# An attention step in a new order on every engine: maxima in two halves, exponentials in 12 buffers, value products in one burst

## The chip, the cores and the metric

The kernel runs on one core of a Trainium2 chip. The metric is the time of one execution on the device in microseconds (us). The names of the engines in the profile are PE (TensorE, its weight loads apart as PEld), DVE (VectorE), ACT (ScalarE), POOL (GpSimd) and SP (SyncE, which here only issues DMAs).

## What is computed

A cross-attention layer and a mixture-of-experts layer, for 32 batches of 112 rows of 256 numbers against a context of 375 rows, in float32:

```python
q, k, v = (split_heads(a @ W.T + b) for a, W, b in ((layernorm(x), Wq, bq), (ctx, Wk, bk), (ctx, Wv, bv)))  # 16 heads of 16
scores = jnp.where(mask == 0, NEG_INF, jnp.einsum('bhqd,bhkd->bhqk', q, k) * scale)
x = x + merge_heads(jax.nn.softmax(scores, -1) @ v) @ Wo.T + bo
flat = layernorm(x).reshape(-1, 256)
topk_vals, topk_idx = jax.lax.top_k(flat @ router_w.T + router_b, 2)       # 8 experts, 2 of them taken
out = sum(cw[e][:, None] * (gelu(flat @ w1[e].T + b1[e]) @ w2[e].T + b2[e]) for e in range(8))
x = x + layernorm(out + flat) * ln_w + ln_b
```

## The kernel before

Four blocks run one after the other: attention, routing, experts, combination. The change is in the first, `attention_block`, which takes the first 680 us or so. Each engine has its program, and they meet at semaphores. Every engine runs its own instructions in order.

The block is a software pipeline over the 32 batches. In step i, TensorE projects the queries and keys of batch i + 1 (jobs xT, Q, K0, K1), forms the scores of batch i for their maxima (`find_max`, 16 heads, sa banks, 3 of them) and its values (V01, V2), forms the transposed scores of batch i - 1 (`attend_scores`, 12 slots n = 0 to 11, sb banks, 2 of them) and multiplies their exponentials by the values (`attend_values`, 4 groups of 3 slots), and does the output projection of batch i - 2 (OT, AT, WO). The second normalisation (X2) and the router's logits (LG) follow in steps i + 3 and i + 4. Small products take turns in two PSUM banks, pj.

Float32 is split into two float16 halves: q into qh and ql, k into kh and kl. They go out to DRAM (`spill`, six DMAs) and come back in another layout (`stack`, six DMAs, three for heads 0 to 7 and three for 8 to 15). VectorE finds the maxima of a head (the largest group of its instructions, `sa<-sa,mask_add`). When all 16 are there, TensorE transposes them (MT), ScalarE negates them into `neg_top` and issues their DMA into row 96 of `stack`, and the next step's score products subtract them. ScalarE takes the exponentials into `pt`, 6 buffers. POOL makes qm, qh and ql out of qf, which ScalarE makes out of the product Q.

Beside this the weights of the experts are split: each step loads a piece of 512 KB (`w_in`), ScalarE writes its high halves (`w1h`, `w_out`), VectorE the low ones, and SyncE stores one of them.

SyncE issues all DMAs of the loop but one, in the order in which its program is written; a semaphore that has not come holds all behind it.

Of the kernel before, what the change touches and what calls it, by code (L numbers as in the profile page):

```python
# [27 lines left out]
ALU = mybir.AluOpType  # L28
# [16 lines left out]
NA, NS = 3, 2  # L45
RING = 2 * CH
# [16 lines left out]
def split_steps(eng, step):  # L63

    def edge(i):
        step(i, i % 2, i + 1 < B, 0 <= i < B, 1 <= i <= B, 2 <= i <= B + 1, i >= 3, i + 2 < B, i + 3 < B)
    for i in (-1, 0, 1, 2, 3, 4):
        edge(i)
    pairs = (B - 3 - 5) // 2
    with eng.Fori(0, pairs) as j:  # L70
        for u in range(2):
            step(j * 2 + (5 + u), 1 - u, True, True, True, True, True, True, True)
    for i in range(5 + 2 * pairs, B + 3):
        edge(i)
# [8 lines left out]
def attention_block(nc, sems, ctx, t, keep_all, rows, w2_halves):  # L83
# [20 lines left out]
    bq_par = sb("bq_par", [P, HALVES, 2], F32)  # L104
# [19 lines left out]
    qf = sb("qf", [P, HALVES, 2, S], F32)  # L124
# [12 lines left out]
    neg_top = sb("neg_top", [PAIRS, 2 * S], F16)  # L137

    mask_t = sb("mask_t", [KC, CH, S], BF16)
    pt = sb("pt", [P, RING, HG * S], F32)  # L140
# [5 lines left out]
    stats2 = sb("stats2", [S, 6], F32)  # L146
    stats_now = sb("stats_now", [S, 6], F32)
# [41 lines left out]
    pj = [ps(f"pj{k}", [P, 512], F32) for k in range(2)]  # L189

    JOBS = ["xT", "OT", "Q", "K0", "K1", "AT", "V01", "V2", "MT", "WO"]
    bank = {job: pj[n % 2] for n, job in enumerate(JOBS)}


    turned2 = sa[0][:, 0:HALVES * S]
    logits_out = sa[1][0:S, 0:E]
    WO_AT, X2_AT, LG_AT = 10, 11, 9
    JOB_AT = {"xT": 0, "OT": 0, "Q": 2, "K0": 3, "K1": 4, "AT": 5, "V01": 6, "V2": 7, "MT": 9, "WO": WO_AT}

# [12 lines left out]
    done = {job: sem("pe_" + job) for job in JOBS + ["X2", "LG"]}  # L212
# [10 lines left out]
    top_out = sem("top_out")  # L223
    top_in, unit_set = sem("top_in"), sem("unit_set")
# [6 lines left out]
    st_taken, varied, rooted, refined = sem("st_taken"), sem("varied"), sem("rooted"), sem("refined")  # L231
# [3 lines left out]
    w_hi, w_lo = sem("w_hi"), sem("w_lo")  # L235
# [21 lines left out]
    def _(sp):  # L257
# [10 lines left out]
        sp.dma_start(X[:, first:B, :], x_rows[:, first:B, :]).then_inc(loaded["x"], 16)  # L268
        for dst, src in ((wo, t["wo"]), (bv[:], t["bv"]), (bo_row[:], t["bo"]), (rw32[:], t["router_w"]),
                         (rb[:], t["router_b"].to_broadcast([S, E]))):  # L270
            sp.dma_start(dst, src).then_inc(loaded["wo"], 16)
        sp.dma_start(keep_all["fixed"][:], t["fixed"]).then_inc(loaded["fixed"], 16)

        def step(i, u, project, find, attend, output, norm, split_next, load_next):

            if load_next:
                reached(sp, ct_hi, i + 2)
                reached(sp, ct_lo, i + 2)
                sp.wait_ge(loaded["x"], 16)
                sp.dma_start(ct[:, 1 - u, :], t["ctxT"][i + 3]).then_inc(ct_in[1 - u], 16)  # L280
            if attend:

                sp.wait_ge(loaded["x"], 16)
                sp.wait_ge(w_hi, i)
                sp.wait_ge(w_lo, i)
                sp.dma_start(w2_halves[i - 1], w2_out[:]).then_inc(w_stored, 16)
            if find:

                sp.dma_start(w_in[:], t["w12"][i]).then_inc(w_loaded, 16)
            if project:  # L290
                w = 1 - u

# [6 lines left out]
                sp.wait_ge(q_lo, i + 2)  # L299
                sp.dma_start(spill[w, 2, :, :, T:ROW], ql[:, w]).then_inc(spilled[w], 16)  # L300
# [4 lines left out]
                if attend:  # L305
                    sp.wait_ge(b_scored[SLOTS // 2 - 1], i)
# [5 lines left out]
                for k in range(HALVES):  # L312
                    if attend and k == 1:
                        sp.wait_ge(b_scored[SLOTS - 1], i)
                    for r in range(3):
                        sp.dma_start(stack[32 * r:32 * r + 32, w, PAIRS // 2 * k:PAIRS // 2 * (k + 1), :],
                                     spill_read[w][r][k]).then_inc(stacked[k][w], 16)

            if norm:

                w = 1 - u
                sp.wait_ge(loaded["x"], 16)
                sp.wait_ge(n_made, i - 2)
                sp.dma_start(row_tiles[i - 3], xn2[:, w, :]).then_inc(n_stored[w], 16)
# [9 lines left out]
    def _(pool):  # L334
# [26 lines left out]
        def step(i, u, project, find, attend, output, norm, split_next, load_next):  # L361
            if project:
                w = 1 - u

                pool.wait_ge(q_biased, i + 2)
                reached(pool, q_lo, i + 1)
                f, fn, g = "p a r s -> p (a r s)", "p a n -> p (a n)", "p a r s -> p (a r) s"
                keep4 = keep[:].unsqueeze(1).to_broadcast([P, 4, S])
                nc.gpsimd.tensor_tensor(qm[:].rearrange(g), qf[:].rearrange(g), keep4,
                                        ALU.mult).then_inc(q_kept, 1)  # L370
                if not isinstance(i, int) or i >= 1:
                    pool.wait_ge(spilled[w], in_spill(i - 1, w))
                nc.gpsimd.tensor_tensor(qh[:, w].rearrange("p a (r s) -> p (a r) s", r=2), qf[:].rearrange(g), keep4,
                                        ALU.mult).then_inc(q_hi, 1)
# [1289 lines left out]
```

## Time and profile before

| | |
|---|---|
| median of three runs | 1214.33 us (1210.85 to 1215.4) |
| the profiled execution | 1213.23 us, its span 1211.3 us |
| TensorE busy | 1014.7 us (84%) |
| VectorE busy | 855.1 us (71%) |
| ScalarE busy | 549.4 us (45%) |
| POOL busy | 431.8 us (36%) |

The times are those of the whole kernel; attention is a little over half of it. Busy shares average over four blocks with different limits, and a busy TensorE is not one at its peak. The rows below are read per stage.

### The profile page before, as it was taken

How to read it: one execution, taken by the hardware profiler on the slowest of the kernel's cores; microseconds unless marked ns; L12 is line 12 of the kernel's file. 1: busy time of each engine (PE TensorE's matmuls, PEld its weight loads, DVE VectorE, ACT ScalarE, POOL GpSimd, SP SyncE). 2: the span in 40 equal slices, each digit the busy share in tenths (PEclk: the TensorE clock that was granted, in tenths of full speed). 3: DMA queues.
4: the chain of work that ended last, by engine and by line, in shares of the span. 5: the costliest groups of instructions: out<-in, count | busy, mean ns of one | idle time of the engine just before them, and what ended most of it. 6: DMA issues, size and time to landing. Idle time of an engine off the chain costs nothing. (4 is left out here: it accounts for less than half of the span.)

```text
span 1211.3 us, 32661 instructions
## 1 busy us (share of the span) xinstructions
PE 1014.7 (84%) x10534; PEld 798.9 (66%) x10535; DVE 855.1 (71%) x2534; ACT 549.4 (45%) x1241; POOL 431.8 (36%) x428
## 2 busy tenths in 40 slices
PE   1589999999999999999999315999999999999371
PEld 1356666666766666666766214888888888888351
DVE  5687777778777877777786694666666666666268
ACT  1256666666666666666665102333333333333143
POOL 4332323232332323233230043344444444442165
PEclk9689999999999999999999656999999999999786
DMA  9644656565555555655552422111111111120494
GB/s 214 157 140 138 174 157 169 155 172 155 166 166 161 169 148 172 165 159 166 161 149 78 172 118 86 37 52 52 43 43 52 52 43 43 52 50 30 113 252 144
DMA packets 131273, 149.17 MB, mean 123 GB/s; under 512 B 37324, under 2 KB 117016, under 8 KB 130072
## 3 DMA queue, kind: packets, MB, share of 16 engines
q1 hardware_dynamic: 123992, 130.06, 38.8%
q0 software_dynamic: 6720, 18.36, 4.9%
q8 instruction: 28, 0.46, 0.2%
q10 hardware_dynamic: 512, 0.12, 0.1%
q14 instruction: 21, 0.17, 0.0%
HBM read 94.03 MB, written 54.35 MB: 122 GB/s over the span
## 5 line engine op out<-in xcount | busy, mean ns | idle before, releaser
L579 DVE CUSTOM_DVE_ANT_0 sa<-sa,mask_add 112x375 f32<-112x375 f32 x512 | 270.8, 569 | 33.6 <-PE sa L755 33.2
L423 ACT ACTIVATE pt<-sb 125x448 f32<-125x448 f32 x384 | 208.8, 545 | 122.8 <-PE sb L771 95.7
L1294 ACT ACTIVATE g<-hb,b 128x256 f32<-128x256 f32 x280 | 117.3, 470 | 269.2 <-PE hb L1258 269.2
L755 PE MATMUL sa<-stack 96*112 96x375 f16 x512 | 159.7, 345 | 45.7 <-DVE top L579 23.7
L1324 DVE CAST hh<-g 128x512 f16<-128x512 f32 x140 | 69.4, 496 | 122.6 <-ACT g L1294 122.6
L1256 PE MATMUL hb<-xt,w1h 128*128 128x256 f16 x560 | 153.7, 274 | 1.7 <-DVE xt L1317 1.7
L1257 PE MATMUL hb<-xt,w1h 128*128 128x256 f16 x560 | 153.7, 274 | 0.0
L1258 PE MATMUL hb<-xt,w1l 128*128 128x256 f16 x560 | 153.6, 274 | 0.0
L1270 PE MATMUL yb<-w2h,hh 128*128 x560 | 152.6, 273 | 0.0
L1272 PE MATMUL yb<-w2h,hl 128*128 x560 | 152.6, 273 | 0.0
L1271 PE MATMUL yb<-w2l,hh 128*128 x560 | 152.6, 273 | 0.0
L1192 POOL DMA_INDIRECT y<-ys,put_now x70 | 74.5, 1064 | 198.3 <-DVE ys L1338 187.7
L354 POOL TENSOR_TENSOR ctl<-ct,cth 128x750 f16<-128x750 f32 x32 | 52.0, 1624 | 254.3 <-ACT cth L408 254.3
L767 PE MATMUL sb<-mask_t,sel 125*128 125x448 bf16 x384 | 137.1, 357 | 4.4 <-DVE bo_all L669 2.2
L771 PE MATMUL sb<-stack 97*128 97x224 f16 x768 | 138.0, 261 | 0.0
L755 PEld LDWEIGHTS sa<-stack 96*112 96x112 f16 x512 | 64.0, 131 | 87.4 <-DVE top L579 54.2
L784 PE MATMUL ot<-pt,vt 125*17 125x112 f32 x3072 | 98.5, 261 | 17.7 <-ACT pt L423 17.7
L771 PEld LDWEIGHTS sb<-stack 97*128 97x128 f16 x768 | 76.3, 99 | 44.1 <-issue 1.4
L1326 DVE TENSOR_TENSOR hl<-g,hh 128x512 f16<-128x512 f32 x140 | 100.9, 721 | 4.8
L784 PEld LDWEIGHTS ot<-pt,vt 125*17 125x17 f32 x3072 | 67.0, 97 | 43.3 <-issue 43.3
L1183 POOL DMA_INDIRECT xr<-rows,take_now x70 | 69.7, 996 | 46.6 <-issue 20.6
L592 DVE SCALAR_TENSOR_TENSOR kl<-pj,bqk,kh 128x375 f16<-128x375 f32 x64 | 39.0, 609 | 48.3 <-ACT kh L455 48.3
(231 smaller groups left out, 2243.7 us busy)
## 6 DMA issues: line engine op xcount, KB each, us to landing
stack<-spill SPq DMA_DIRECT2D x192, 149.8 KB, 3.2
w_in<-in_w SPq DMA_DIRECT2D x32, 512.0 KB, 4.6
ct<-in_ctxT SPq DMA_DIRECT2D x32, 375.0 KB, 3.2
spill<-kh SPq DMA_DIRECT2D x64, 187.5 KB, 3.4
w_halves<-w_out SPq DMA_DIRECT2D x32, 256.0 KB, 3.3
spill<-qh SPq DMA_DIRECT2D x64, 112.0 KB, 2.5
y<-y SPq DMA_DIRECT2D x16, 448.0 KB, 11.8
spill<-kl SPq DMA_DIRECT2D x32, 187.5 KB, 3.5
```

What stands on the lines that cost most here:

```text
L423: nc.scalar.activation(pt[0:KC, n % RING, :], sbk[n % NS][0:KC, 0:HG * S], ACT.Exp, scale=SCORE_SCALE).then_inc(b_exp[n], 1)
L579: V.tensor_tensor_reduce(sa[h % NA][0:S, 0:T], sa[h % NA][0:S, 0:T], mask_add[:], 1.0, -3.0e38, ALU.add, ALU.max, top[:, u, h:h + 1]).then ...
L755: MM(sa[h % NA][0:S, 0:T], stack[0:96, u, h // 2, T + q:T + q + S], stack[0:96, u, h // 2, 0:T], start=True, stop=True).then_inc(a_scored[ ...
L767: MM(sbk[n % NS][:, 0:HG * S].rearrange("p (h s) -> p h s", h=HG), sel[:], mask_t[:, c, :].unsqueeze(1).to_broadcast([KC, HG, S]), start=T ...
L771: last = MM(sbk[n % NS][:, 2 * S * q:2 * S * (q + 1)], stack[:, w, 2 * g + q, KC * c:KC * c + P], stack[:, w, 2 * g + q, T:ROW], start=Fal ...
L784: last = MM(ot[32 * j:32 * j + DV, g * S:(g + 1) * S], vt[:, w, c, HG * g + j, :], pt[0:KC, (CH * g + c) % RING, j * S:(j + 1) * S], start ...
L1256: MM(out, w1h[:, e1, a, cols], xt[:, u, a, :], start=(a == 0), stop=False)
L1257: MM(out, w1h[:, e1, a, cols], xt[:, u, HALVES + a, :], start=False, stop=False)
L1258: last = MM(out, w1l[:, e1, a, cols], xt[:, u, a, :], start=False, stop=(a == HALVES - 1))
L1270: MM(out, hh[:, w, f, tok], w2h[:, e2, f, :], start=(f == 0), stop=False)
L1271: MM(out, hh[:, w, f, tok], w2l[:, e2, f, :], start=False, stop=False)
L1272: last = MM(out, hl[:, w, f, tok], w2h[:, e2, f, :], start=False, stop=(f == FC - 1))
```

## The change

The steps of all five engines are written in a new order. Maxima are transposed, negated and sent in two halves (M0 in the step itself, M1 at the start of the next), and SyncE issues their DMAs. The 16 score products for maxima are spread over the whole step. The exponentials have 12 buffers, and the value products stand together at the end of a step. X2 and LG move from the sa banks to the two pj banks. q is biased by two activations of 112 columns instead of four, and POOL applies the parity and the mask in one factor. The second normalisation moves from VectorE to ScalarE, and `stats_now` goes away. At the head, X is loaded behind wo.

The diff, cut to its core:

```diff
-NA, NS = 3, 2
-RING = 2 * CH
+NA, NS, NP = 3, 2, 2
...
-    pt = sb("pt", [P, RING, HG * S], F32)
+    pt = sb("pt", [P, SLOTS, HG * S], F32)
...
+    USERS = (("xT", "OT", "K1", "M0", "V2", "X2",),
+             ("M1", "K0", "Q", "V01", "AT", "LG", "WO",),)
...
+            if find:
+                if not isinstance(i, int) or i >= 1:
+                    sp.wait_ge(w1_lo, i)
+                    sp.wait_ge(w2_lo, i)
+                sp.dma_start(w_in[:], t["w12"][i]).then_inc(w_loaded, 16)
...
-                for half in range(HALVES):
-                    for r in range(2):
-                        last = nc.scalar.activation(qf[:, half, r, :], bank["Q"][:, half * S:(half + 1) * S],
-                                                    ACT.Identity, scale=parity[:, r:r + 1],
-                                                    bias=bq_par[:, half, r:r + 1])
...
+            if find:
+                act.wait_ge(w_loaded, 16 * i + 16)
+                nc.scalar.mul(w1h[:, i, :], w_in[:, 0, :], WE).then_inc(w1_hi, 1)
+            if attend:
+                exponentials(3, i)
+            if project:
+                act.wait_ge(done["Q"], i + 2)
+                reached(act, q_hi, i + 1)
+                for half in range(HALVES):
+                    last = nc.scalar.activation(qf[:, half, :], bank["Q"][:, half * S:(half + 1) * S], ACT.Identity,
+                                                bias=bqk16[:, 0, half:half + 1])
+                last.then_inc(q_biased, 1)
...
+            if norm:
+                act.wait_ge(refined, (i - 3) * 5 + 5)
...
+                nc.scalar.activation(xn2[:, w, :], X[:, i - 3, :], ACT.Identity, scale=rstd2[:], bias=shift2[:]).then_inc(n_made, 1)
...
+        def minus_maxima(half, b, u):
+            sp.wait_ge(top_out[half], b + 1)
...
+            sp.dma_start(stack[96:97, u, half * 4:half * 4 + 4, T:ROW], neg_top[:, half, :]).then_inc(top_in[half], 16)
...
+            if attend:
+                attend_values(0, i - 1, w)
+            if attend:
+                attend_values(1, i - 1, w)
+            if attend:
+                attend_values(2, i - 1, w)
+            if attend:
+                attend_values(3, i - 1, w)
```

What it does to the order, in three places of the steady loop. Names are the tiles above; a group that repeats is left out.

First SyncE's queue over one step, before:

```order
L280 DMA ct<-in_ctxT 128x750
L286 DMA w_halves<-w_out 128x2x512
L289 DMA w_in<-in_w 128x1024
L298 DMA spill<-qh 256x1x224 [waits q_hi,stacked11,stacked01]
L300 DMA spill<-ql 256x1x224 [waits q_lo]
L304 DMA spill<-kh 256x1x375 [waits k_hi1,k_hi0]
L309 DMA spill<-kl 256x1x375 [waits k_lo1,k_lo0,b_scored5]
L316 DMA stack<-spill 32x4x599 [waits spilled1]
L316 DMA stack<-spill 32x4x599 [waits b_scored11]
L324 DMA rows<-xn 112x256
```

After, from the middle of one step to the middle of the next (L277 is the first line of a step):

```order
L339 DMA stack<-neg_top 1x4x224 [waits b_scored5,top_out0]
L314 DMA stack<-spill 32x4x599 [waits spilled0]
L320 DMA ct<-in_ctxT 128x750
L324 DMA rows<-xn 112x256
L330 DMA stack<-spill 32x4x599 [waits spilled0,b_scored11]
L277 DMA w_in<-in_w 128x1024
L282 DMA w_halves<-w_out 128x2x512
L339 DMA stack<-neg_top 1x4x224 [waits b_scored11,top_out1]
L291 DMA spill<-qh 256x1x224 [waits q_hi,stacked11,stacked01]
L299 DMA spill<-kh 256x1x375 [waits k_hi0,k_hi1,stacked11,stacked01]
L303 DMA spill<-kl 256x1x375 [waits k_lo1,k_lo0]
L306 DMA spill<-ql 256x1x224 [waits q_lo]
```

The load of w_in, which stood two issues ahead of qh and behind ct, now stands behind the second three stack loads; ql goes last of the spills, and two DMAs of neg_top are new.

Second ScalarE's order, between the third exponential (b_scored2) of a step and the seventh, before:

```order
L423 ACTIVATE pt<-sb 125x448 [waits b_pv2,b_scored2]
L446 ACTIVATE qf<-pj,bq_par,parity 128x112 [waits q_hi,pe_Q]
L446 ACTIVATE qf<-pj,bq_par,parity 128x112 x3
L423 ACTIVATE pt<-sb 125x448 [waits b_pv3,b_scored3]
L455 ACTIVATE kh<-pj,bqk 128x375 [waits spilled0,pe_K0]
L423 ACTIVATE pt<-sb 125x448 [waits b_pv3,b_scored4]
L455 ACTIVATE kh<-pj,bqk 128x375 [waits spilled0,pe_K1]
L423 ACTIVATE pt<-sb 125x448 [waits b_pv3,b_scored5]
L461 CAST att<-pj 128x224 [waits pe_WO,pe_AT]
L423 ACTIVATE pt<-sb 125x448 [waits b_pv0,b_scored6]
L432 ACTIVATE w1h<-w_in 128x512 [waits w_loaded]
L434 ACTIVATE w_out<-w_in 128x512 [waits w_stored]
```

After, from the second exponential to the fifth:

```order
L427 ACTIVATE pt<-sb 125x448 [waits b_pv0,b_scored1]
L452 ACTIVATE kh<-pj,bqk 128x375 [waits spilled0,pe_K0]
L427 ACTIVATE pt<-sb 125x448 [waits b_pv0,b_scored2]
L458 ACTIVATE w1h<-w_in 128x512 [waits w_loaded]
L427 ACTIVATE pt<-sb 125x448 [waits b_pv1,b_scored3]
L465 ACTIVATE qf<-pj,bqk 128x112 [waits q_hi,pe_Q]
L465 ACTIVATE qf<-pj,bqk 128x112
L427 ACTIVATE pt<-sb 125x448 [waits b_pv1,b_scored4]
L474 ACTIVATE kh<-pj,bqk 128x375 [waits spilled0,pe_K1]
```

w1h, the first that needs w_in, has moved from behind the seventh exponential to behind the third, and qf from ahead of it to behind it.

Third TensorE's order around a group of value products (ot), before:

```order
L755 MATMUL sa<-stack 112x375 [waits a_top5,stacked11]
L784 MATMUL ot<-pt,vt 17x112 [waits v_out2,b_exp2,ot_out,b_exp1,b_exp0]
L784 MATMUL ot<-pt,vt 17x112 x11
L755 MATMUL sa<-stack 112x375 [waits a_top6]
L767 MATMUL sb<-mask_t,sel 128x448 [waits b_exp3]
L771 MATMUL sb<-stack 128x224 x2
L755 MATMUL sa<-stack 112x375 [waits a_top7]
L755 MATMUL sa<-stack 112x375 [waits a_top8]
```

After, at the end of a step:

```order
L758 MATMUL pj<-wo,att 112x256
L844 MATMUL ot<-pt,vt 17x112 [waits v_out01,v_out2,b_exp2,ot_out,b_exp1,b_exp0]
L844 MATMUL ot<-pt,vt 17x112 x11
L844 MATMUL ot<-pt,vt 17x112 [waits b_exp5,b_exp4,b_exp3]
L844 MATMUL ot<-pt,vt 17x112 x11
L844 MATMUL ot<-pt,vt 17x112 [waits b_exp8,b_exp7,b_exp6]
L844 MATMUL ot<-pt,vt 17x112 x11
L844 MATMUL ot<-pt,vt 17x112 [waits b_exp11,b_exp10,b_exp9]
L844 MATMUL ot<-pt,vt 17x112 x11
L859 MATMUL pj<-ident,top 4x112 [waits x2_out,a_top15]
L859 MATMUL pj<-ident,top 4x112
L826 MATMUL sb<-mask_t,sel 128x448 [waits top_in0,b_exp10]
```

Four groups in four places have become one run of 48 products.

## Rows read from the trace of the kernel before

**Rows 1.** The page: the span, and one costly group (columns as in its part 5).
```profile
span 1211.3 us, 32661 instructions
...
L423 ACT ACTIVATE pt<-sb 125x448 f32<-125x448 f32 x384 | 208.8, 545 | 122.8 <-PE sb L771 95.7
```

**Rows 2.** Window: length, PE, PEld, DVE, ACT, POOL busy (instructions), clock, DMA share, GB/s.
```profile
100.00:590.00 490.00, 454.32 (x5412) 332.96 (x5411) 386.65 (x1348) 316.85 (x711) 154.48 (x151) 1.00 0.58 162
```

**Rows 3.** Timeline of ScalarE: one instruction, 22 steps apart (start, duration).
```profile
197.22 0.33 ACT L479 ACTIVATE neg_top<-pj 8x224 f16<-8x224 f32 x1
...
619.67 0.33 ACT L479 ACTIVATE neg_top<-pj 8x224 f16<-8x224 f32 x1
```

**Rows 4.** Waits, 300 to 396 us (five steps): total us, times, longest.
```profile
PEld sa L755 <- DVE top L579: 8.4, 15, 0.7
PE ot L784 <- ACT pt L423: 2.7, 5, 0.5
...
SPq L316 <- DMA spill<-kl: 14.2, 5, 3.1
```

**Rows 5.** Timeline of TensorE: one value group and the product behind it.
```profile
303.15 0.52 PEld L784 LDWEIGHTS ot<-pt,vt 125*17 125x17 f32 x24 [0.22 <-issue]
...
303.85 0.37 PE L755 MATMUL sa<-stack 96*112 96x375 f16 x1
```

**Rows 6.** Timeline of SyncE's queue, one step.
```profile
301.22 0.35 SPq L289 DMA_DIRECT2D w_in<-in_w  x1
304.67 1.21 SPq L298 DMA_DIRECT2D spill<-qh  x2
305.93 0.61 SPq L300 DMA_DIRECT2D spill<-ql  x1
306.64 1.23 SPq L304 DMA_DIRECT2D spill<-kh  x2
307.98 0.57 SPq L309 DMA_DIRECT2D spill<-kl  x1
311.47 4.22 SPq L316 DMA_DIRECT2D stack<-spill  x6
315.97 0.34 SPq L324 DMA_DIRECT2D rows<-xn  x1
```

**Rows 7.** Timelines of ScalarE and POOL in the same step.
```profile
300.75 1.45 ACT L446 ACTIVATE qf<-pj,bq_par,parity 128x112 f32<-128x112 f32 x4 [0.92 <-PE pj L707]
...
306.94 0.62 ACT L432 ACTIVATE w1h<-w_in 128x512 f32 x1
...
302.36 1.13 POOL L369 TENSOR_TENSOR qm<-qf,keep 128x448 f32<-128x448 f32 x1 [2.67 <-ACT qf L446]
303.45 1.14 POOL L373 TENSOR_TENSOR qh<-qf,keep 128x448 f16<-128x448 f32 x1
```

**Rows 8.** Timeline of SyncE's queue at the head of the kernel.
```profile
28.52 0.33 SPq L280 DMA_DIRECT2D ct<-in_ctxT  x1
...
36.30 2.72 SPq L316 DMA_DIRECT2D stack<-spill  x6
39.12 0.36 SPq L280 DMA_DIRECT2D ct<-in_ctxT  x1
39.53 0.43 SPq L289 DMA_DIRECT2D w_in<-in_w  x1
48.79 1.19 SPq L298 DMA_DIRECT2D spill<-qh  x2
```

**Rows 9.** DMA issues (count, KB, median us to landing): 39.5 to 41 us; 300 to 396 us.
```profile
w_in<-in_w SPq DMA_DIRECT2D x1, 512.0 KB, 5.4
...
w_in<-in_w SPq DMA_DIRECT2D x5, 512.0 KB, 4.6
```

**Rows 10.** Windows: a stretch with idle time and the next (columns as in rows 2).
```profile
100.00:104.00 4.00, 2.35 (x35) 1.50 (x34) 1.70 (x8) 2.23 (x4) 0.87 (x1) 0.95 0.70 149
104.00:107.40 3.40, 3.40 (x18) 2.48 (x17) 3.25 (x11) 1.16 (x3) 0.74 (x1) 0.55 0.46 116
```

More of the change, by code:

```diff
@@ L71, in split_steps @@
         for u in range(2):
[L72 to L73 removed]
+            step(j * 2 + (5 + u), 1 - u, True, True, True, True, True, True, True, True)
+    for i in range(5 + 2 * pairs, B + 4):
         edge(i)
@@ L309, in step @@
                 sp.dma_start(spill[w, 1, :, :, 0:T], kl[:, w]).then_inc(spilled[w], 16)
-                sp.wait_ge(spilled[w], in_spill(i + 1, w))
[L312 to L317, printed above, removed]
+            if project:
+                sp.wait_ge(q_lo, i + 2)
+                sp.dma_start(spill[w, 2, :, :, T:ROW], ql[:, w]).then_inc(spilled[w], 16)
@@ new lines, in bank_free @@
+        def bank_free(job, i):
+            jobs = next(jobs for jobs in USERS if job in jobs)
+            n = jobs.index(job)
+            earlier = [(other, back) for back in (3, 2, 1) for other in jobs] + [(other, 0) for other in jobs[:n]]
+            for other, back in reversed(earlier):
+                k = i - back if isinstance(i, int) else i
+                waits = emptied(other, k)
+                if waits:
+                    for s, ahead in waits:
+                        pe.wait_ge(s, i + (ahead - back))
+                    return
@@ L844, in step @@
-            if not later and i == 1:
+            if isinstance(i, int) and i == 1:
                 pe.wait_ge(mask_made, 1)
@@ new lines, in step @@
+            if find:
+                find_max(0, i, u)
+            if find:
+                find_max(1, i, u)
+            if attend:
+                attend_scores(2)
+            if find:
+                find_max(2, i, u)
+            if attend:
+                attend_scores(3)
+            if output:
+                pe.wait_ge(ot_out, i - 1)
+                bank_free("OT", i)
+                for g in range(GROUPS):
+                    last = nc.tensor.transpose(bank["OT"][0:S, g * P:(g + 1) * P], ots[:, g * S:(g + 1) * S], ident[:])
+                last.then_inc(done["OT"], 1)
@@ new lines, in step @@
+            if find:
+                pe.wait_ge(a_top[7], i + 1)
+                bank_free("M0", i)
+                for q in range(2):
+                    last = nc.tensor.transpose(bank["M0"][0:PAIRS // 2, q * S:(q + 1) * S],
+                                               top[:, u, 0 + q:8:2], ident[0:S, 0:S])
+                last.then_inc(done["M0"], 1)
+            if find:
+                find_max(11, i, u)
+            if attend:
+                attend_scores(8)
+            if find:
+                find_max(12, i, u)
```

808 lines of the change are left out of this document (438 added, 370 removed).

## The prediction

> **What bounds the kernel now.** The page comes first, for the span, 1211.3 us [rows 1]; the profiled execution took 1213.23 us, 1.1 us under the median of the runs. Then the windows by stage [rows 2]: the attention loop is most of the change's field, TensorE is busy 454 of 490 us in it at full clock, VectorE 387, ScalarE 317. Then the same instruction in many steps, as a clock for the loop: the maxima are negated at 197.22 us and, 22 steps later, at 619.67 us [rows 3], so one step takes 422.45 / 22 = 19.20 us. Then the waits of five steps [rows 4]: TensorE's queue stands for VectorE's maxima 8.4 us and for exponentials 2.7 us, together 2.2 us a step. VectorE in turn is not full, 15.2 us of 19.2 [rows 2]. So the step is set by TensorE and VectorE blocking each other in order: all 16 maxima stand in the first 8 of 14 slots, and TensorE can't go past a score product whose bank has not been read. TensorE's own work is about 17.0 us. Last SyncE's queue [rows 6], which now has 3.1 us of free time before its first spill (301.57 to 304.67) and three more for landings.
>
> **The change, part by part.** (1) Maxima are spread between other products over the whole step, with the same three banks. If nothing else binds, the 2.2 us of blocking go. (2) The four groups of value products stand together. One group takes 0.70 us to the next product [rows 5], of which the trace shows 0.52 us of weight loads; joining saves the rest three times, 0.5 us, and little more for entering. The second transpose of maxima costs about 0.2 us. TensorE's work becomes about 16.5 us (16.2 to 17.0). (3) ScalarE: two activations of qf instead of four, which now take 1.45 us [rows 7], so 0.7 us less; a second negation of 0.33 us [rows 3] and VectorE's second normalisation come to it, which together I put at no more than that, and one DMA issue leaves. Both engines stay under 16 us and lie beside TensorE. (4) POOL has the same three products of q, 1.09 and 1.14 us for the first two [rows 7]; the broadcast operand I cost at nothing, its neighbours being of the same size.
>
> (5) SyncE's queue decides. It is in order, and the change moves the load of the FFN weights (w_in) there: now it is issued before the wait for q_hi and lands long before ScalarE reads it, 5.7 us after issue (301.22 to 306.94) [rows 6, 7]. After the change it is the first issue of a step, behind the last stack load of the step before, and ScalarE wants it three exponentials earlier, ahead of qf. This closes a ring: q_hi, spills, stack loads, w_in, ScalarE's w1h, an exponential, qf, POOL's qm and qh, and the next q_hi. One turn of it is one step, so its length is a floor for the step. I add it up, with 0 at the first issue of a spill (304.67 in the old trace):
>
> - qh twice 1.21, gap 0.05, kh twice 1.23, gap 0.11, kl 0.57, gap 0.1, ql 0.61: all issued at 3.9 [rows 6]. The first negated maxima (0.3 to 0.65) are hidden behind the spills' landing: kl alone took 3.5 us from issue, and the stack load started at 311.47, 6.8 after 0. As a smaller transfer now comes last, I take 6.6 (6.0 to 6.8). This wait, 14.2 us in five steps now [rows 4], stays whole.
> - Three stack loads. Six took 2.72 us when nothing held them [rows 8], so three 1.36: at 8.0. Then ct 0.36 and rows 0.34 with gaps of 0.1 to 0.3: at 9.0. Three more: at 10.4. w_in is issued at 10.5 (10.1 to 10.8).
> - Its landing. In steady steps it takes 4.6 us, at the head of the kernel 5.4 [rows 9], and there it stood right behind six stack loads and ct, as it will now. From the first stack load to that landing it was 39.53 + 5.4 - 36.30 = 8.6 us [rows 8, 9]; with rows' 112 KB, which is 0.4 more at the rate of its neighbours, 9.0. Both ways give 15.6 to 15.9. I take 15.65, since the head is nearest; the lower end is 10.5 + 4.6 = 15.1, or 14.1 with all gaps at their least.
> - ScalarE: w1h 0.62 less the 0.1 by which it overlaps the next, the exponential 0.54 [rows 1, 7] less 0.1, qf half of 1.45: with handovers 1.75. POOL: 0.16, 1.09, 1.14. SyncE 0.1. Together 4.25.
>
> The ring is 15.65 + 4.25 = 19.9 us. It is longer than TensorE's 16.5, so the blocking that is removed turns into a wait at ScalarE's w1h, and TensorE stands idle 3.4 us in every step, at the score product that needs the exponential behind w1h.
>
> Is anything else on that ring? A late start of TensorE after its idle time must still give K1 and kl, the first negated maxima, and b_scored[11] before SyncE asks for them (1.3, 2.6, 6.6 and 9.1 after 0). Laying TensorE's products in their new order behind the exponential, at 0.16 to 0.2 us a product of 375 columns and 0.4 a score group, puts them at about 0.5, 1, 3 and 5 (estimates). So they are covered by 0.8 us or more, and what ends last is SyncE's issue and landing.
>
> (6) The head. The load of X no longer stands before the first spills: SyncE waited for it until 28.52 [rows 8]. The queue's bytes stay, so the first stack load comes at about 33 instead of 36.30, w_in lands at 41.6, and the next q_hi is at 45.4 instead of 48.79: 3.4 us gained. The tail I cost at nothing (-3 to +3): its last steps lose the projections in both.
>
> The sum: from 48.79 to q_hi of step 13 at 304.67, and 17 more steps of 19.20, the old kernel needs 582.3 us for 30 steps, 19.41 on average. Time = 1213.2 - 3.4 + 30 x (ring - 19.41). At 19.9 this is 1224.5 us, some 0.8% over the median before.
>
> **Rivals.** (A) The load lands as it does in steady steps now (4.6) or the spills sooner: ring 19.4 to 19.75, time 1209 to 1220, no change that can be told. For it: DMA engines are busy 58% only [rows 2]. Against: the head shows this very order of transfers, at 5.4 [rows 8, 9]. (B) The ring is shorter, by gaps and landings at their low ends, 18.4 to 19.35: 1180 to 1208. (C) Faster by much: the ring does not bind, TensorE does at 16.5 to 16.9. Then 1213 - 3 - 30 x 2.7 = 1129 us. It decides when the ring falls under 16.9, three microseconds below my sum; w_in would have to land three microseconds sooner. For it speaks only that the maxima are cleanly spread. (D) The idle time each step lowers TensorE's clock: at 100 to 104 us it was busy 2.35 of 4 us, and then the clock granted was 0.55 over 3.4 us, the lower level, 1.2 GHz, for most of it [rows 10]. One such stretch a step costs TensorE 1.7 us, which its idle time mostly swallows. Ten microseconds at the lower level cost 5, and then b_scored[11] comes about 0.9 us after SyncE asks: 30 x 0.9 = 27 us more, 1250.
>
> The Trainium skill (TensorE: Matmul & The Clock Gate, HAM oscillation — how this bites in real kernels) says that an engine that waits for a DMA between bursts has its clock lowered at each such wait. By that rule (D) would come in every step; the trace agrees at 104 us and shows no step of the steady loop with such a wait.
>
> **How the numbers follow.** Ring 19.75 to 20.4 (1220 to 1240): 0.42, the forecast. (A) 0.22. (B) 0.16. (C) 0.12. (D), or a landing longer still, over 1240: 0.08. A measurement of this kernel can tell about 0.5% or 6 us from no change. Faster by more is (B) and (C), 0.28; the same is (A), 0.22; slower is the rest, 0.50. The range leaves out (C), the lower half of (B) and (D), which is a little over 2 in 10: 1195 to 1240. The forecast's own range is 1220 to 1240.
>
> **What would show it.** Right: steps of 19.9 us, ScalarE idle some 3 us before w1h waiting for the DMA of w_in, TensorE idle about as long before the sixth score product, hardly a wait of TensorE for maxima, w_in's landing near 5.2 us, value groups 0.52 us apart. Wrong: steps of 17 us with TensorE full (ring not closed), or w1h with no wait, or TensorE's clock at half in most steps.

## The result and the profile after

The changed kernel takes 1247.63 us (median of 4 runs, 1242.45 to 1250.19), the kernel before 1214.68 on the same chip: ratio 1.0272, interval [1.0232, 1.0313]. It is slower, as forecast, but by 33 us where 10 were forecast, and 8 us above the top of the range. The profiled execution took 1250.19 us.

The page of the changed kernel: the span, then two of its groups (columns as in rows 1; the exponentials, which rows 1 show for before, and the values).

```profile
span 1248.4 us, 32900 instructions
...
L427 ACT ACTIVATE pt<-sb 125x448 f32<-125x448 f32 x384 | 205.3, 545 | 16.4 <-PE sb L830 11.3
...
L844 PE MATMUL ot<-pt,vt 125*17 125x112 f32 x3072 | 79.8, 259 | 0.0
```

The window that answers to [rows 2] (columns as there):

```profile
100.00:590.00 490.00, 435.07 (x5116) 345.90 (x5118) 336.54 (x1213) 289.62 (x665) 146.14 (x143) 0.92 0.55 151
```

TensorE, VectorE and ScalarE are all less busy than in [rows 2], TensorE's clock has fallen from 1.00 to 0.92, and the DMA engines are busy 55% of the time. Nothing is full. So one has to look for a chain, and it shows in SyncE's queue, one whole step (start, duration; answers to [rows 6]):

```profile
314.06 1.24 SPq L291 DMA_DIRECT2D spill<-qh  x2
315.47 1.18 SPq L299 DMA_DIRECT2D spill<-kh  x2
316.74 0.58 SPq L303 DMA_DIRECT2D spill<-kl  x1
317.36 0.63 SPq L306 DMA_DIRECT2D spill<-ql  x1
318.30 0.64 SPq L339 DMA_DIRECT2D stack<-neg_top  x1
320.73 1.28 SPq L314 DMA_DIRECT2D stack<-spill  x3
322.29 0.36 SPq L320 DMA_DIRECT2D ct<-in_ctxT  x1
323.04 0.34 SPq L324 DMA_DIRECT2D rows<-xn  x1
323.49 1.40 SPq L330 DMA_DIRECT2D stack<-spill  x3
325.14 0.36 SPq L277 DMA_DIRECT2D w_in<-in_w  x1
325.75 0.42 SPq L282 DMA_DIRECT2D w_halves<-w_out  x1
326.26 0.68 SPq L339 DMA_DIRECT2D stack<-neg_top  x1
334.51 0.57 SPq L291 DMA_DIRECT2D spill<-qh  x1
```

It goes on at ScalarE, then at POOL (timelines of the two engines, in brackets the idle time before and what ended it):

```profile
330.57 0.63 ACT L458 ACTIVATE w1h<-w_in 128x512 f32 x1 [2.73 <-DMA w_in<-in_w]
331.11 0.53 ACT L427 ACTIVATE pt<-sb 125x448 f32<-125x448 f32 x1
331.53 0.59 ACT L465 ACTIVATE qf<-pj,bqk 128x112 f32<-128x112 f32 x2
```

```profile
332.20 1.13 POOL L386 TENSOR_TENSOR qm<-qf,parity_keep 128x448 f32<-128x448 f32 x1 [7.70 <-ACT qf L465]
333.29 1.13 POOL L389 TENSOR_TENSOR qh<-qf,parity_keep 128x448 f16<-128x448 f32 x1
```

These rows close the ring (the chain from a step's first spill round to that of the next): a spill is issued at 314.06, the weights' load at 325.14 (11.1 later), w1h starts at 330.57 (16.5), and the next spill goes out at 334.51 (20.45). On average of the 24 steps from 100 to 590 us the parts are 6.83 us from the first spill to the first stack load, 4.65 from there to w_in, 5.12 to w1h and 3.98 to the next spill. The waits from 300 to 396 us agree (totals, times, longest; they answer to [rows 4]):

```profile
ACT w1h L458 <- DMA w_in<-in_w: 13.4, 5, 3.1
PEld sb L826 <- ACT pt L427: 11.8, 5, 2.8
```

ScalarE stands for the load in every step and TensorE behind it for an exponential. The 8.4 us that TensorE waited for maxima in [rows 4] are gone: the change did what it says, and the time came back as another wait.

Where the time went can be read from the first issue of a spill in a step: 45.90 us for the first and 661.80 for the 31st, 30 steps of 20.53 us on average. Before they were 48.79 and 631.06, 19.41 on average. So the head gave 2.9 us, the 30 steps cost 33.6, the last steps of the block (to the first load of w2h) 1.5, and what is behind it, in this one profile, 4.8. The two executions are 1250.19 - 1213.23 = 37.0 us apart, and these terms sum to 37.0. The last one is scatter as far as the runs tell: behind the first load of w2h the changed kernel takes 532.5, 535.2 and 530.4 us in three profiles, the kernel before 527.6 and 525.6, and the versions below that differ from the changed kernel in attention alone 525.3 to 531.6.

### The profile page after: what moved, and what is told of

It is laid out like the page before. It is cut to its first block and busy times, and to the rows that moved or that the text cites. A ratio compares the mean times of both kernels' runs of the same rounds, so it can differ in the third digit from the quotient of the medians.

```text
span 1248.4 us, 32900 instructions
## 1 busy us (share of the span) xinstructions
PE 1030.9 (83%) x10598; PEld 843.4 (68%) x10599; DVE 821.2 (66%) x2470; ACT 540.8 (43%) x1241; POOL 432.8 (35%) x428
## 5 line engine op out<-in xcount | busy, mean ns | idle before, releaser
L598 DVE CUSTOM_DVE_ANT_0 sa<-sa,mask_add 112x375 f32<-112x375 f32 x512 | 277.3, 556 | 155.5 <-PE sa L811 155.1
L427 ACT ACTIVATE pt<-sb 125x448 f32<-125x448 f32 x384 | 205.3, 545 | 16.4 <-PE sb L830 11.3
L811 PE MATMUL sa<-stack 96*112 96x375 f16 x512 | 166.8, 351 | 13.9 <-DMA stack<-spill 13.1
L1433 DVE CAST hh<-g 128x512 f16<-128x512 f32 x140 | 65.2, 465 | 123.9 <-ACT g L1403 123.8
L386 POOL TENSOR_TENSOR qm<-qf,parity_keep 128x448 f32<-128x448 f32 x32 | 36.3, 1133 | 245.4 <-ACT qf L465 245.4
L1435 DVE TENSOR_TENSOR hl<-g,hh 128x512 f16<-128x512 f32 x140 | 103.4, 738 | 4.8
L826 PEld LDWEIGHTS sb<-mask_t,sel 125*128 125x128 bf16 x384 | 38.4, 100 | 81.2 <-ACT pt L427 77.9
L811 PEld LDWEIGHTS sa<-stack 96*112 96x112 f16 x512 | 71.2, 141 | 28.8 <-DMA stack<-spill 16.1
L1292 POOL DMA_INDIRECT xr<-rows,take_now x70 | 68.9, 985 | 46.1 <-issue 20.5
L844 PE MATMUL ot<-pt,vt 125*17 125x112 f32 x3072 | 79.8, 259 | 0.0
```

The lines of the kernel that those rows point to most:

```text
L427: nc.scalar.activation(pt[0:KC, n, :], sbk[n % NS][0:KC, 0:HG * S], ACT.Exp, scale=SCORE_SCALE).then_inc(b_exp[n], 1)
L598: V.tensor_tensor_reduce(sa[h % NA][0:S, 0:T], sa[h % NA][0:S, 0:T], mask_add[:], 1.0, -3.0e38, ALU.add, ALU.max, top[:, u, h:h + 1]).then ...
L811: MM(sa[h % NA][0:S, 0:T], stack[0:96, u, h // 2, T + q:T + q + S], stack[0:96, u, h // 2, 0:T], start=True, stop=True).then_inc(a_scored[ ...
L826: MM(sbk[n % NS][:, 0:HG * S].rearrange("p (h s) -> p h s", h=HG), sel[:], mask_t[:, c, :].unsqueeze(1).to_broadcast([KC, HG, S]), start=T ...
```

## The experiments

The experiments ran in five sets on chips of unequal pace: the kernel before took 1216.6, 1225.2, 1240.6, 1249.3 and 1250.3 us in them. So every time below stands beside that of the kernel before on its own chip, and in three sets beside that of the changed kernel, which came to 1.0246, 1.0292 and 1.0218 of it. A step is the mean over 30 of them, from the first issues of a spill, unless said otherwise. Where a version is set against the changed kernel or against w1h late on its own chip, their executions do not overlap, except for w_in early and w1h late together against w1h late alone.

### Does the ring set the step? w1h later, out of the ring

```diff
-            if find:                                # ahead of an exponential and qf
-                act.wait_ge(w_loaded, 16 * i + 16)
-                nc.scalar.mul(w1h[:, i, :], w_in[:, 0, :], WE).then_inc(w1_hi, 1)
...
+            if find:                                # behind exponential 6
+                act.wait_ge(w_loaded, 16 * i + 16)
+                nc.scalar.mul(w1h[:, i, :], w_in[:, 0, :], WE).then_inc(w1_hi, 1)
```

> The changed kernel, with one move: ScalarE's w1h stands behind exponential 6 instead of behind exponential 2, so that qf and exponential 3 no longer wait for the load of w_in. Ring theory (the step is as long as the chain q_hi, spills, stack loads, w_in, w1h, exponential, qf, qm, qh): the chain is cut, and a step falls from 20.5 us to what ends next, 17 to 17.8 us (TensorE's work of 16.5, or the chain over the stack loads, find_max(0), Q and qf, by my sum 17.6); in all 1140 to 1165 us. Clock theory (the added time comes from TensorE's lowered clock, 0.92 in the loop): the move changes no work, so the time stays near 1240. Queue theory (SyncE simply has two more DMAs per step to issue): no change, 1247.

Measured: 1156.02 us against 1240.62 before, ratio 0.931 [0.9251, 0.9369], steps of 17.7 us. Repeated on another chip:

> The changed kernel with w1h made behind the last exponential, as measured once before, as the measure for the run with both edits on the same chip: 0.925 to 0.937 of the kernel before.

Measured: 1161.88 against 1249.25, ratio 0.9283 [0.9228, 0.9339], steps of 18.0. Three lines of ScalarE moved take away about 3 us a step. No DMA has another place, and no work is saved. Its window, and the wait that now stands in TensorE's queue (300 to 396 us):

```profile
100.00:590.00 490.00, 467.91 (x5989) 371.18 (x5988) 385.18 (x1407) 332.21 (x776) 167.24 (x166) 1.00 0.66 178
```

```profile
PEld sa L811 <- DMA stack<-spill: 4.8, 6, 1.3
```

The clock is back at 1.00 and the DMA engines are busy 66%, so bandwidth was not what limited the changed kernel. What remains is a shorter ring, without w_in: q_hi, spills, stack loads, scores, exponentials, qf.

### Is the lower clock a cause?

The changed kernel twice more, once as a measure for others, and the kernel before once more:

> The changed kernel as it is, on the chip on which the first experiments ran. It sets the reference for moving w_in alone. If the ring's transfers are slower on this chip, as the kernel before is (1240 against 1214 us), its steps are 20.5 to 21.3 us and its time 1250 to 1280; then w_in ahead of the second three stack loads (1249) gained up to 2%. If the two are equal, that move gained nothing, and where w_in stands among the last transfers does not matter.

> The changed kernel itself, as the measure on the same chip for the three that follow: 1.02 to 1.03 of the kernel before, steps of 20.4 to 21.0 us.

> The kernel before as it is, for its trace on this chip. One look: where its 26 us more than on the first chip are. If it is in the landings of DMAs (spills 3.5 us and stack loads 3.1 us there), the kernel before is bound by a chain over DMAs too, and not only by TensorE and VectorE blocking each other, as the prediction has it: landings longer by 0.5 to 0.8 us and steps of about 20 us.

Measured: 1258.18 us, ratio 1.0246 [1.0192, 1.03]; 1251.42, ratio 1.0292 [1.0218, 1.0366], steps of 20.56; and 1225.54 us in a single execution of the kernel before. Its trace bears on what bounds the kernel before: its steps take 19.85 us against 19.41 on the first chip, the medians to landing over the loop are 3.9 and 4.0 us for the spills of kh and kl against 3.4 and 3.5, and from 300 to 396 us the first stack load stands for them 16.7 us against 14.2 [rows 4], 0.5 us a step. The stack loads land no later (3.2 us), TensorE's clock over the loop is 0.99, and its queue's wait for maxima is 9.2 us against 8.4. So the spills' landing seems to be a part of the step of the kernel before; no run changed that landing by itself.

The second execution of the changed kernel happens to answer the question of the clock. Two windows of 100 us of it:

```profile
300.00:400.00 100.00, 83.11 (x1067) 65.60 (x1066) 69.05 (x251) 59.47 (x138) 30.57 (x30) 1.00 0.56 152
400.00:500.00 100.00, 88.04 (x1054) 68.54 (x1053) 67.39 (x245) 58.50 (x136) 29.60 (x29) 0.91 0.56 154
```

In one TensorE has the upper level, 2.4 GHz, throughout; in the next it is busy longer for no more instructions, at 0.91. The first spills of their steps lie at 295.85, 397.59 and 499.19 us: five steps of 20.35 us at clock 1.00, five of 20.32 at 0.91. The clock costs TensorE 5 us in 100, and nothing of it reaches the step, since TensorE's work isn't in the ring. TensorE stands idle 16.9 us in the first of these windows (3.4 a step) and 12.0 in the second. In the first profile of the changed kernel one sees where the clock falls (windows, one step):

```profile
329.00:331.00 2.00, 0.55 (x5) 0.23 (x2) 1.41 (x7) 0.43 (x1) 0.00 (x0) 1.00 0.52 189
331.00:334.50 3.50, 2.81 (x14) 1.93 (x15) 0.89 (x3) 2.26 (x7) 2.22 (x2) 0.76 0.00 0
```

TensorE stood idle for 1.45 of 2 us, waiting for the exponential, and then part of the next stretch is at the lower level, 1.2 GHz. The Trainium skill (TensorE: Matmul & The Clock Gate, HAM oscillation — how this bites in real kernels) has an engine that waits for a DMA between bursts lose its clock at each wait. Here TensorE waits for a DMA by way of an exponential. The trace agrees in most of the loop (granted clock 0.92 in the first profile) and not from 300 to 400 us above (1.00), where the idle time was no shorter.

### Does each term of the ring count? POOL's order

```diff
-                nc.gpsimd.tensor_tensor(qm[:], biased, kept, ALU.mult).then_inc(q_kept, 1)
                 ...
                 nc.gpsimd.tensor_tensor(qh[:, w]..., biased, kept, ALU.mult).then_inc(q_hi, 1)
+                nc.gpsimd.tensor_tensor(qm[:], biased, kept, ALU.mult).then_inc(q_kept, 1)
```

> The changed kernel with two lines of GpSimd exchanged: the high query parts qh, on which the next image's spills hang, are made before the masked query means qm, not behind them. In the changed kernel qm takes 1.1 us of the way from the exponentials to the first spill. Theory (the step is a ring of transfers that runs through GpSimd, 20.5 us a step): the ring gets 1.1 us shorter, to 19.4, over 30 steps 33 us off the changed kernel, which is 0.995 to 1.0 of the kernel before, 1215 to 1230 us by the chip. If the landing of the input weights drifts later as it is asked for earlier, half of that. Rival (TensorE's work or its lower clock sets the step): no change, 1.02 to 1.025 of the kernel before.

Measured: 1244.27 us against 1249.25 before, ratio 0.9958 [0.9931, 0.9985]. Again, with the changed kernel beside it:

> The changed kernel with qh ahead of qm on GpSimd, again, beside its control. Theory: the ring is 1.1 us shorter, but the first run's trace showed the first stack load 7.3 us behind the first spill where the changed kernel had 6.7, so part goes to the spills' landing: 0.4 to 1.0 us a step, 12 to 30 us below the control, ratio 0.975 to 0.99 to it. Rival: no change to the control.

Measured: 1220.71 us, ratio to the kernel before 1.003 [0.9997, 1.0063], and 30.7 us (2.5%) below the changed kernel on the same chip; steps of 19.66 where that had 20.56. The exchange of two POOL instructions neither saves nor adds work and gives 0.9 us of the 1.1 us that it takes out of the ring: over the loop the way from w1h to the next spill falls from 3.98 to 2.93 us, and w_in takes 0.1 longer to w1h (5.19 for 5.09). A kernel whose step is set by TensorE or by bandwidth wouldn't answer to it.

### What sets the landing of w_in?

In the ring w_in was issued 11.1 us behind the first spill (11.5 on average) and not 10.5. The runs that follow ask what its issue and landing hang on. First the load in two halves, of which w1h reads only the first:

```diff
-                sp.dma_start(w_in[:], t["w12"][i]).then_inc(w_loaded, 16)
+                sp.dma_start(w_in[:, 0, :], t["w12"][i][:, 0, :]).then_inc(w_loaded, 16)
+                sp.dma_start(w_in[:, 1, :], t["w12"][i][:, 1, :]).then_inc(w_rest, 16)
```

> The changed kernel with the load of the input weights (512 KB) issued as two loads of 256 KB, the half that w1h reads first, the other directly behind it with a semaphore of its own. Nothing is reordered and no byte is saved. Theory (the landing is the time of the bytes, and w1h hangs on it in the ring): if the first half's packets go first, it lands in 3.0 to 3.8 us in place of 4.7 to 5.0, the step falls by about 1.2 to 1.8 us to 18.8 to 19.3, 36 to 54 us off the changed kernel, ratio 0.96 to 0.97 to it. Rival (transfers of one queue run side by side on the DMA engines, so both halves land together): no gain, and 0.4 us of SyncE more. Rival (the clock or TensorE's work sets the step): no change.

Measured: 1224.49 us, ratio to the kernel before 1.0088 [1.0053, 1.0122], 26.9 us (2.2%) below the changed kernel on the same chip, steps of 19.81. The gain lies between the theory's and the rival's: from the issue to w1h it was 4.9 us on average of 5 steps in the changed kernel and is 4.4 on average of 4. ScalarE's waits for it in these steps, of the split load and then of its control:

```profile
320.62 0.63 ACT L459 ACTIVATE w1h<-w_in 128x512 f32 x1 [2.97 <-DMA w_in<-in_w]
339.73 0.63 ACT L459 ACTIVATE w1h<-w_in 128x512 f32 x1 [1.21 <-DMA w_in<-in_w]
```

```profile
311.99 0.63 ACT L458 ACTIVATE w1h<-w_in 128x512 f32 x1 [3.62 <-DMA w_in<-in_w]
332.61 0.63 ACT L458 ACTIVATE w1h<-w_in 128x512 f32 x1 [3.85 <-DMA w_in<-in_w]
```

Half the bytes do not land in half the time; that the stack loads ahead in the queue are the reason is likely and not shown. The Trainium skill (DMA: Bandwidth & Descriptors, Rules for kernel authors) says of two transfers to disjoint partition halves that they serialize and that one should not bother to split. The halves here are of another kind, each over all 128 partitions, and no run shows their bandwidth; that the first can be waited for by itself is worth 27 us, since only it is in the ring. Over the loop (24 and 25 steps) the mean from issue to w1h falls by 0.6 us, from 5.09 to 4.49, and w_in is issued 0.14 sooner behind the first stack load, together nearly the whole 0.75 by which the step fell.

Then the store of 256 KB behind w_in, held back:

```diff
+            if attend:
+                minus_maxima(1, i - 1, w)
             if attend:
+                if not isinstance(i, int) or i < B:
+                    sp.wait_ge(w_loaded, 16 * i + 16)
                 ...
                 sp.dma_start(w2_halves[i - 1], w2_out[:]).then_inc(w_stored, 16)
-            if attend:
-                minus_maxima(1, i - 1, w)
```

> The changed kernel with the store of the weights' halves (256 KB), which SyncE issues 0.6 us behind the load of the input weights, held back until that load has landed. Theory (bytes queued behind a transfer make it land later, which is why the landing took 4.7 to 5.4 us and w1h came 0.9 us later than forecast): the load lands 0.4 to 0.9 us sooner and the step falls to 19.8 to 20.1, 12 to 25 us off the changed kernel, 1.005 to 1.015 of the kernel before. Rival (only bytes ahead of a transfer count): the load lands as before and the time is that of the changed kernel, 1.02 to 1.025; a store that then lies in the way of the next spills would make it longer still, 1.03.

> The changed kernel with the store of the weights' halves held back until the input weights have landed, again, beside its control. The first run's landing was 4.5 us against 4.7 to 5.0, its steps 20.9 us on a chip of unknown pace. Theory (bytes behind count): 5 to 20 us below the control. Rival (they do not, or what the load gains the spills lose): within 0.5% of the control.

Measured: first 1264.48 us, ratio to the kernel before 1.0125 [1.0076, 1.0174]; then, with the changed kernel on the same chip, 1237.94, ratio 1.0206 [1.0123, 1.0289], 13.5 us (1.1%) below the changed kernel, steps of 20.31 for 20.56. The medians to landing from 300 to 396 us, the changed kernel and then this one:

```profile
w_in<-in_w SPq DMA_DIRECT2D x5, 512.0 KB, 4.6
w_halves<-w_out SPq DMA_DIRECT2D x5, 256.0 KB, 4.7
```

```profile
w_in<-in_w SPq DMA_DIRECT2D x5, 512.0 KB, 4.6
w_halves<-w_out SPq DMA_DIRECT2D x5, 256.0 KB, 2.2
```

The store itself lands in half the time when it stands alone, w_in hardly sooner (over the whole loop 4.9 for 5.1). So bytes behind a load cost it 0.1 to 0.2 us, not the 0.4 to 0.9 that I had supposed. Of the 13.5 us the 30 steps have 7.6, of which the landing explains about 5; the head has 1.7, and the rest lies behind the loop. The edit also puts a DMA of neg_top ahead of the store, and no run tells the two moves apart.

Last, w_in ahead of the second three stack loads:

```diff
-                sp.dma_start(w_in[:], t["w12"][i]).then_inc(w_loaded, 16)            # first in step i
...
+                sp.dma_start(w_in[:], t["w12"][i + 1]).then_inc(w_loaded, 16)        # ahead of the stack loads of heads 8 to 15
```

> The changed kernel, with one move in SyncE's program: w_in is issued ahead of the second three stack loads instead of behind them; ScalarE is left as it is. Ring theory: the chain stays closed and gets shorter by what was taken out of it, 1.7 us of issue (9.4 instead of 11.1 us behind q_hi) and 0.6 to 1 us of landing (450 KB less ahead of it): a step of 18.0 to 18.3 us, in all 1155 to 1180 us. Clock theory and queue theory: the same work on every engine and the same issues, so 1240 to 1250.

Measured: 1248.95 us, ratio 1.0064 [1.0037, 1.0091], far from the 1155 to 1180 expected, and steps of 20.62. By its time it had gained nothing, by its ratio 2%; so it was repeated beside the changed kernel:

> The changed kernel with the load of the input weights issued ahead of the second three stack loads, again, now beside its control. In the first run it was issued 1.5 us earlier, counted from the first stack load, and landed 6.2 to 6.4 us after issue in place of 4.7 to 5.1. Theory (landing by all the bytes of the queue about it): what is gained at the issue is nearly all lost in the landing, ratio to the control 0.985 to 1.0. Rival (the issue's place counts in full, 1.5 us a step): 45 us below the control, 0.964.

> The changed kernel itself as the control on the same chip: 1.005 to 1.03 of the kernel before, by the chip; steps of 20.4 to 21.0 us.

Measured: 1253.51 us, ratio 1.0034 [1.0012, 1.0056], and for the changed kernel 1276.83, ratio 1.0218 [1.0183, 1.0253]. So it gains 23.3 us (1.8%), 0.7 us a step (20.75 for 21.45), a little more than the theory's band and half of the rival's. Why not the whole, the two timelines show; with w_in early, then the control (SyncE's first stack loads and w_in):

```profile
319.99 1.27 SPq L309 DMA_DIRECT2D stack<-spill  x3
322.91 0.36 SPq L324 DMA_DIRECT2D w_in<-in_w  x1
```

```profile
336.62 1.28 SPq L314 DMA_DIRECT2D stack<-spill  x3
...
341.01 0.36 SPq L277 DMA_DIRECT2D w_in<-in_w  x1
```

and ScalarE's w1h of the same step, again early and then control:

```profile
329.37 0.63 ACT L458 ACTIVATE w1h<-w_in 128x512 f32 x1 [2.92 <-DMA w_in<-in_w]
```

```profile
347.28 0.63 ACT L458 ACTIVATE w1h<-w_in 128x512 f32 x1 [4.25 <-DMA w_in<-in_w]
```

From the first stack load, w_in goes out 2.9 us later in place of 4.4, and w1h comes 9.4 us later in place of 10.7; this step of the control is a slow one. On average over the loop w_in goes out 2.9 in place of 4.7 us behind the first stack load, 1.8 sooner, but takes 6.6 in place of 5.4 to w1h, 1.2 longer; the median to landing rises from 5.3 to 6.4 us. What has changed beside it is that three stack loads are now issued behind it instead of ahead. Place in the queue counts, but here only by some 0.7 of 1.8 us.

Both edits together, and w_in ahead of all six stack loads:

> Both moves together. Ring theory: the chain is already cut by the first, so the second adds little; a step of 17 to 17.6 us, 1135 to 1160 us, within 0.5% of w1h moved alone. If the second still gives over 10 us, SyncE's order bounds in another way too. Clock theory and queue theory: 1240 to 1250.

> The changed kernel with w_in issued still earlier by SyncE: ahead of all six stack loads, in the time in which the queue waits for the spills to land. ScalarE as it is. Ring theory: w_in lands about 12 us behind q_hi instead of 16.5, so the chain over it is 16.3 us and the next one binds, over the stack loads, find_max(0), Q and qf, which w_in ahead of them makes longer by its bytes: a step of 17.8 to 18.8 us, 1165 to 1200 us. If w_in's landing is set by all the bytes on the queue, wherever it stands, as the last move suggests, it stays at 1245 to 1260.

Measured: 1162.35 us, ratio 0.9358 [0.9296, 0.942], for both; with w1h out of the ring an earlier w_in gives nothing (the change of w1h alone had 1156.02 on that chip). And 1239.7, ratio 1.0125 [1.0078, 1.0173], where 1165 to 1200 were expected. There ScalarE no longer waits for w_in at w1h, and another wait took over (300 to 396 us):

```profile
PEld sa L810 <- DMA stack<-spill: 11.3, 4, 3.1
```

With 512 KB ahead of them the stack loads land later (median over the loop 5.3 us, and 3.9 in the changed kernel on that chip), and the scores, which also lead to the next q_hi, wait for them. Measured against 1258.18 for the changed kernel on that chip the move gains 18 us, so the expected time counted too little for what it costs the stack loads.

### The same ring in the kernel before

```diff
+            if find:                                # SyncE: first in the step
+                reached(sp, w_lo, i)
+                sp.dma_start(w_in[:], t["w12"][i]).then_inc(w_loaded, 16)
...
+                if n == 2 and find:                 # ScalarE: ahead of qf
+                    act.wait_ge(w_loaded, 16 * i + 16)
+                    nc.scalar.mul(w1h[:, i, :], w_in[:, 0, :], WE)
```

> The kernel before, with only the two moves that close the chain: w_in is issued first in a step, behind all six stack loads and rows, and ScalarE's w1h stands ahead of qf. Ring theory: it is enough by itself; from its own rows, w_in is issued 12.0 us behind the first spill, lands 4.9 us later, and w1h, four activations of qf, qm and qh take 4.5: steps of 21.4 us instead of 19.2, 1255 to 1295 us. Theories that put the loss on the new order of TensorE, on its clock or on more DMAs: no change from 1214.

Measured: 1258.36 us, ratio 1.0141 [1.0081, 1.0201], steps of 20.85. The order of w_in and w1h alone, put into the old layout, makes it slower by 18 us. That is less than expected: the step is 20.85 us and not 21.4, as its w_in landed in a median of 4.3 us and not 4.9, and the step to compare with, taken as 19.2 us, was longer here: by the times it was about 20.2 on this slower chip (an estimate, 20.85 less 18 us over 30 steps). ScalarE waited for w_in at w1h in 18 of 24 steps from 100 to 590 us, 14.1 us in all, and TensorE still for maxima. So in the old layout the ring is closed in most steps, but is not all that binds.

### What the rest of the change is worth

The value products again in four places, in the kernel with w1h late:

```diff
+            if attend:
+                attend_values(0, i - 1, w)          # and likewise groups 1 and 2, each in an earlier place
...
-            if attend:
-                attend_values(0, i - 1, w)
-            if attend:
-                attend_values(1, i - 1, w)
-            if attend:
-                attend_values(2, i - 1, w)
```

> The kernel with w1h moved back (1156 us), with its value products in four places again instead of in one burst. Each entry and exit costs what the trace of before shows, 0.18 us of idle weight loads and a little: 0.5 to 0.8 us of TensorE a step. If TensorE's work bounds this version, 1170 to 1182 us; if the chain over the stack loads bounds it, most is hidden, 1156 to 1166.

Measured: 1182.25 us, ratio 0.9646 [0.9613, 0.968]. The version with one burst did not run on this chip. It had ratios of 0.931 and 0.9283, so by ratios this one is 3.7% or 43 us slower; by the steps, 18.5 for 17.7 and 18.0, and by times only 20 to 26. That is 0.5 to 0.8 us a step by the steps, 0.7 to 0.9 by the times and 1.4 by the ratios, so at least the 0.5 us that the prediction gave to the joining. How much of this is weight loads, and how much is that the order of exponentials and values moves the projection of q, isn't told apart.

### The best version: w1h late and qh first

In this run, as in all with w1h late, w1h stands behind exponential 6 of 0 to 11; the recorded expectations of this run and of the repeat put it behind the last exponential, and that of this run gives the earlier step as 17.3 us where the trace has 17.7.

> The input weights' high half w1h made behind the last exponential and qh ahead of qm, together. With w1h late the ring through the input weights is open and the step was 17.3 us, so GpSimd's 1.1 us should hang on a shorter chain now: theory: spills start up to 1.1 us sooner after the exponentials; if the exponentials to qh to spills to stack loads to scores still set the step, 16.3 to 17.0 us and 1130 to 1150 us (0.91 to 0.925 of the kernel before); if TensorE's own work sets it, no change from w1h late alone, 0.93.

Measured: 1132.02 us against 1249.25 before, ratio 0.9065 [0.9018, 0.9112], 29.9 us below the version with w1h late alone on the same chip (1161.88), steps of 16.95 for 18.00. The shorter ring, through spills, stack loads, scores and exponentials, had bound that version too. The window of the best version:

```profile
100.00:590.00 490.00, 482.18 (x6292) 385.93 (x6290) 396.51 (x1453) 344.14 (x802) 168.98 (x168) 1.00 0.66 177
```

TensorE is busy 98% at full clock. It beats the kernel before by 9.3%, and the changed kernel, by the ratios of both, by 11 to 12%.

## Why the prediction missed

- **That the blocking goes**: held. TensorE no longer waits for maxima, and its work of a step is near the 16.5 us forecast: in the best version it is busy 98% of the time, at steps of 16.95 us, which is 16.7. The prediction's own terms, 17.0 - 0.5 + 0.2, also give 16.7 and not 16.5.
- **What bounds the kernel before**, that "the step is set by TensorE and VectorE blocking each other in order": not shown to be the whole. On a chip where the spills land 0.5 us later, its step is 0.4 us longer at nearly full clock, so the queue's wait for the spills, which rows 4 have at 14.2 us in five steps, seems to bound it too. How much of the step each of the two sets stays open.
- **That the ring closes and where**: held. w1h waits 2.7 us for w_in (3 forecast), TensorE 2.1 for the exponential behind it (3.4 forecast), and w1h late frees 3 us a step.
- **The size of the ring**, "the ring is 15.65 + 4.25 = 19.9 us": this step failed, and the term that was mis-sized is SyncE's queue from the stack loads to w_in, "w_in is issued at 10.5 (10.1 to 10.8)". It came at 11.5 on average of the loop. The first stack load stood at 6.67 in the step shown and at 6.83 on average (6.6 forecast). Between it and w_in lay 4.65 us on average where 3.9 were forecast: there are gaps of 0.3 and 0.4 us around ct where 0.1 to 0.3 were taken, the last three stack loads start at 9.4 and not at 9.0, and w_in goes out at 11.1, in every other step at 11.7, since the last stack load and w_in are then 0.85 us apart (304.42 and 305.27), where the program's loop turns over. The landing, from issue to w1h, was 5.1 us on average of five steps, as forecast (5.15). From w1h to the next spill ScalarE, POOL and SyncE took 4.0 in place of 4.25. In sum the ring measured 20.5: 30 times 0.63 is 18.9 of the 26 us between the forecast and the profiled execution.
- **The head** gave 2.9 us (3.4 forecast). There the sum had a slip: w_in landing at 41.6 and a last part of 4.25 make 45.85 and not 45.4, and 45.90 was measured. **The tail**, costed at nothing, took 1.5, and the later blocks 4.8 in this profile, which the prediction leaves out and which is within the scatter of these blocks.
- **The range** was too narrow on the upper side. The upper ends of my own bands, w_in issued at 10.8, landing 5.4 and the last part 4.25, make a ring of 20.45, about what came and just over the range's 20.4 (1240 us); I had followed the low ends down to 14.1 and not the high ones up, and left 0.08 for all above. By the chances given, what the range leaves out is 0.28, nearer 3 in 10 than the "little over 2 in 10" stated.
- **Rival (D)**, the lower clock at 1250 us: its condition came (clock 0.92 in the loop) and the time, 1250.19 in the profiled execution, is the one it gave, but by another way. The steps are equally long at clock 1.00 (20.35 us) and at 0.91 (20.32). That its number fits is luck.
- **Rivals (A) and (B)** did not come; **(C)**, TensorE as the bound at 16.5 to 16.9 us and 1129 us, is what the kernel does once w1h and qh stand elsewhere: 1132 us, though on a slower chip.

## What to carry to other kernels

When engines work through fixed orders, follow the data of one step round to the same instruction of the next and add up that ring, the queues' gaps included; its length is a floor, however idle every engine is. Here 0.75 us of gaps in one queue, thirty times over, were the largest part of what the forecast lacked. A reader placed early in one engine's order (here w1h ahead of qf) can pull a transfer into the ring that has no business there, and moving three lines can be worth more than all that was laid out anew. To test such a ring, exchange two instructions that cost the same in either order, as qm and qh: if the step answers, the chain through them sets it, at least in part.

## What the runs showed of the hardware

- The same kernel differs by up to 3% between chips (kernel before 1214.7 to 1250.3 us), and landings differ with it: the spill of ql takes a median of 3.5 us on one chip and 4.1 on another, both over the loop of the changed kernel. So two kernels are compared on one chip: by times of unlike chips w_in's place in the queue seemed worth nothing, on one chip 23 us.
- An earlier issue is not worth its whole lead: 512 KB with three stack loads of 150 KB issued behind instead of ahead took a median of 6.4 us to land in place of 5.3, so that an issue 1.8 us sooner shortened the step by 0.7. A store of 256 KB behind a load of 512 KB cost it no more than 0.2 us.
- Half of a load of 512 KB, waited for by itself, came only 0.6 us sooner than the whole (4.5 for 5.1 us from issue to reader, means over the loop).
- TensorE's lower clock cost nothing where TensorE waits in every step: in one execution it was idle 3.4 us a step at a granted clock of 1.00 and 2.4 us at 0.91, and the steps were equally long.
